# A decoder layer: new stage orders, three hidden buffers, a last expert taken tile by tile, and other dummy products

## What was changed

PE now runs "warm 6" ahead of the four "kv 0" stages, and once more before "flag"; VectorE's "csplit early" and "flag" move forward. In the later stages "warm" issues half as many products, of the rounded projection weights (128x128 by 128x256, float32r), and two "warm 8" are new: before "maxima 0 1" and before "probs 1 0 0". The hidden tiles have three buffers in place of two, "in" runs two tasks ahead of "out", and END_LEAD is 7. The last three tasks' "out" are done tile by tile in "tail", with a bank for each tile of the last result, and VectorE takes it in "last" steps. ScalarE's and VectorE's orders are adapted.

```diff
-END_LEAD = 6
+END_LEAD = 7
 FINISH_PARTS = 6
+TAIL = 3
...
-q 0, kv 0 0, kv 0 1, kv 0 2, kv 0 3, warm 6, turn xnT 1, count, sum 0, context early, linear 0, kv 1 0, flag,
+q 0, warm 6, kv 0 0, kv 0 1, kv 0 2, kv 0 3, turn xnT 1, count, sum 0, context early, linear 0, kv 1 0, warm 6, flag,
...
-enter 1, q 0, kv 0 0, kv 0 1, kv 0 2, kv 0 3, least, sum 0, split xnT 1, linear 0, csplit early, kv 1 0, flag,
+enter 1, q 0, kv 0 0, kv 0 1, kv 0 2, kv 0 3, least, sum 0, split xnT 1, csplit early, linear 0, flag, kv 1 0,
...
-maxima 0 0, qturn 0 2, qturn 0 3, warm 6, maxima 0 1, maxima 0 2, q 1, sum 1, maxima 0 3, qturn2 0 0, qturn2 0 1,
...
+maxima 0 0, qturn 0 2, qturn 0 3, warm 6, warm 8, maxima 0 1, maxima 0 2, q 1, sum 1, maxima 0 3, qturn2 0 0,
...
+warm 8, probs 1 0 0, norm 0 1, probs 1 0 1, values 1 0 0, maxima 2 1, qturn2 2 0, qturn 2 3, probs 1 1 0, maxima 2 2,
...
-    out, finish = [("in", 0)], []
+    out, finish = [("in", 0), ("in", 1)], []
     for n, (u, b) in enumerate(TASKS):
-        out += [("in", n + 1)] if n + 1 < len(TASKS) else []
+        if n >= len(TASKS) - TAIL:
+            break
+        out += [("in", n + 2)]
+        out += [("in", n + 3)] if n + 3 == len(TASKS) - 1 else []
+
         out += [("out", n)] + finish[0:1]
         finish = finish[1:]
         e, k = UNITS[u]
@@ -171,7 +177,8 @@
             out.append(("add", e, b))
         if u == NU - 1:
             finish = finish + [("finish", b, part) for part in range(FINISH_PARTS)]
-    return out + finish
+    return out + finish + [("tail",)] + [("last", part) for part in range(4)]
...
-    HHI = qtf[:, 0:1024].rearrange("p (r t) -> p r t", r=2)
-    HLO = qtf[:, 1024:2048].rearrange("p (r t) -> p r t", r=2)
-    HLOW = m["mterm"][:, 0:2 * S].rearrange("p (r t) -> p r t", r=2)
-    HID = m["xtf"][:, 0, :, :]
+    mqf = m["mq"][1].rearrange("p i h k -> p (i h k)")
+    HHI = [qtf[:, 0:S], qtf[:, S:2 * S], mqf[:, 0:S]]
+    HLO = [qtf[:, 2 * S:3 * S], qtf[:, 3 * S:4 * S], mqf[:, S:2 * S]]
+    HLOW = [m["mterm"][:, 0:S], m["mterm"][:, S:2 * S], share[:, S:2 * S]]
+    HID = [m["xtf"][:, 0, 0, :], m["xtf"][:, 0, 1, :], share[:, 0:S]]
+    NHID = len(HID)
...
+    def y_bank(e, b, i):
+
+        if (e, b) == (E_ - 1, B - 1):
+            return banks[4 + i][:, 0:D]
+        t = NT * b + i
+        return banks[4 + t // 2][:, (t % 2) * D:(t % 2 + 1) * D]
...
-                    if n >= 2:
-
-                        act.wait_ge(s["h_split"], n - 1)
-                    act.activation(HID[:, n % 2, :], bank("h", n)[:, :], ACT.Relu).then_inc(s["act_emptied"], 1)
+                    if n >= NHID:
+
+                        act.wait_ge(s["h_split"], n - NHID + 1)
+                    elif n == NHID - 1:
+
+                        filled(act, "st", 2 if K == 2 else 2 * B - 1, 1, K - 1, 3)
+                    act.activation(HID[n % NHID], bank("h", n)[:, :], ACT.Relu).then_inc(s["act_emptied"], 1)
                     emptied(act, "h", n)
-                    if n >= 2:
-
-                        act.wait_ge(s["y_step"], 2 * (n - 1))
+                    if n >= NHID:
+
+                        act.wait_ge(s["y_step"], 2 * (n - NHID + 1))
+                    elif n == NHID - 1:
+
+                        filled(act, "qT2", 2 * B - 1, NT - 1)
                     else:
 
                         filled(act, "st", 2 if K == 2 else 2 * B - 1, 1, K - 1, 3)
-                    act.activation(HHI[:, n % 2, :], HID[:, n % 2, :], ACT.Square).then_inc(s["h_high"], 1)
+                    act.activation(HHI[n % NHID], HID[n % NHID], ACT.Square).then_inc(s["h_high"], 1)
...
+                def last_rows(part):
+
+                    if part < 3:
+                        statistics(B - 1, lambda i: gather_rows(E_ - 1, B - 1, i), ([0, 1], [2], [3])[part], each=True)
+                    else:
+                        roots()
+                        apply_roots(m["xr"], m["xr"], B - 1, s["out_ready"])
...
+            def keep_warm_dense(steps, into):
+
+                pe.wait_ge(s["w_split"], PIECE["wp"])
+                for _ in range(steps // 2):
+                    pe.matmul(banks[into][:, 0:D], m["wpH"][:, 0, 0:P], m["wpH"][:, 0, :], start=True, stop=True)
...
+                    alone = (e, b) == (E_ - 1, B - 1)
                     for i in range(NT):
-                        t = NT * b + i
-                        y = banks[4 + t // 2][:, (t % 2) * D:(t % 2 + 1) * D]
-                        if k == 0 and e:
+                        if k == 0 and alone:
+
+                            if i < 2:
+                                pe.wait_ge(s["y_emptied"], y_read[e, 0] + 2 * i + 2)
+                            else:
+                                pe.wait_ge(s["y_emptied"], y_read[e - 1, b] + 2 * i - 2)
+                        elif k == 0 and e:
 
                             pe.wait_ge(s["y_emptied"], y_read[e - 1, b] + 2 * (i // 2) + 2)
-                        for p, (x_, y_) in enumerate((("H", "H"), ("H", "L"), ("L", "H"))):
-
-                            ins = pe.matmul(y, {"H": HHI, "L": HLO}[x_][:, n % 2, i * P:(i + 1) * P],
-                                            expert_weights(y_, u)[:, D:2 * D],
-                                            start=(k == 0 and p == 0 and t % 2 == 0),
-                                            stop=(k == LAST[e] and p == 2), skip_group_check=True)
+                        ins = y_rows(n, i)
...
+                def y_rows(n, i):
+                    u, b = TASKS[n]
+                    e, k = UNITS[u]
+                    alone = (e, b) == (E_ - 1, B - 1)
+                    for p, (x_, y_) in enumerate((("H", "H"), ("H", "L"), ("L", "H"))):
+                        ins = pe.matmul(y_bank(e, b, i), {"H": HHI, "L": HLO}[x_][n % NHID][:, i * P:(i + 1) * P],
+                                        expert_weights(y_, u)[:, D:2 * D],
+                                        start=(k == 0 and p == 0 and (alone or i % 2 == 0)),
+                                        stop=(k == LAST[e] and p == 2), skip_group_check=True)
+                    return ins
+
+                def tail_rows():
+
+                    n = len(TASKS) - 1
+                    for i in range(2):
+                        pe.wait_ge(s["h_split"], n)
+                        y_rows(n - 2, i)
+                        y_rows(n - 1, i)
+                    pe.wait_ge(s["h_split"], n + 1)
+                    for i in range(NT):
+                        if i >= 2:
+                            y_rows(n - 2, i)
+                            y_rows(n - 1, i)
+                        y_rows(n, i).then_inc(s["y_step"], 1)
```

More of the change, by code:

```diff
@@ L108 @@
 kv 1 2, keys 0 0, turn x1T 0, keys 0 1, query 0, kturn 0 0, kv 1 3, kturn 0 1, qturn 0 0, warm 6, qturn 0 1,
-maxima 0 0, qturn 0 2, qturn 0 3, warm 6, maxima 0 1, maxima 0 2, q 1, sum 1, maxima 0 3, qturn2 0 0, qturn2 0 1,
-linear 1, context 1 0, qturn2 0 2, qturn2 0 3, turn aoT 1, attended 1, probs 0 0 0, values 0 0 0, qturn 1 0,
-keys 1 0, qturn 1 1, qturn 1 2, qturn 1 3, maxima 1 0, kturn 1 0, probs 0 0 1, maxima 1 1, probs 0 1 0, turn x1T 1,
-values 0 0 1, maxima 1 2, qturn2 1 0, qturn2 1 1, keys 1 1, probs 0 1 1, values 0 1 0, maxima 1 3, query 1, norm 0 0,
@@ L113 @@
[L113 to L117, removed]
@@ L118 @@
-qturn2 3 3, norm 2 0, values 2 1 0, probs 3 0 0, values 2 1 1, probs 3 0 1, values 3 0 0, norm 2 1, turn x2T 0,
-probs 3 1 0, values 3 0 1, route 0, experts 1, probs 3 1 1, values 3 1 0, experts 2, values 3 1 1, norm 3 0,
-norm 3 1, experts 3, turn oxT 1, experts 2, project 1, experts 6, experts 3, turn x2T 1, experts 1, route 1, experts 4"""
+maxima 0 0, qturn 0 2, qturn 0 3, warm 6, warm 8, maxima 0 1, maxima 0 2, q 1, sum 1, maxima 0 3, qturn2 0 0,
+qturn2 0 1, linear 1, context 1 0, qturn2 0 2, qturn2 0 3, turn aoT 1, attended 1, probs 0 0 0, values 0 0 0,
@@ new lines @@
+qturn 1 0, keys 1 0, qturn 1 1, qturn 1 2, qturn 1 3, maxima 1 0, kturn 1 0, probs 0 0 1, maxima 1 1, probs 0 1 0,
+turn x1T 1, values 0 0 1, maxima 1 2, qturn2 1 0, qturn2 1 1, keys 1 1, probs 0 1 1, values 0 1 0, maxima 1 3,
+query 1, norm 0 0, kturn 1 1, qturn2 1 2, qturn2 1 3, values 0 1 1, qturn 2 0, qturn 2 1, qturn 2 2, maxima 2 0,
+warm 8, probs 1 0 0, norm 0 1, probs 1 0 1, values 1 0 0, maxima 2 1, qturn2 2 0, qturn 2 3, probs 1 1 0, maxima 2 2,
+values 1 0 1, qturn2 2 1, probs 1 1 1, values 1 1 0, maxima 2 3, qturn 3 0, qturn2 2 2, qturn 3 1, values 1 1 1,
@@ new lines @@
+qturn2 2 3, qturn 3 2, norm 1 0, probs 2 0 0, maxima 3 0, probs 2 0 1, norm 1 1, qturn 3 3, qturn2 3 0, maxima 3 1,
+turn oxT 0, values 2 0 0, probs 2 1 0, values 2 0 1, maxima 3 2, probs 2 1 1, qturn2 3 1, maxima 3 3, project 0,
+qturn2 3 2, qturn2 3 3, norm 2 0, values 2 1 0, probs 3 0 0, values 2 1 1, probs 3 0 1, values 3 0 0, norm 2 1,
+turn x2T 0, probs 3 1 0, values 3 0 1, route 0, experts 1, probs 3 1 1, values 3 1 0, experts 2, values 3 1 1,
```

(57 more changed lines are left out.)

## The program it belongs to

```python
# linear attention, with q and k through elu + 1
x = layernorm(x + attn(x))          # attn: layer norm, Wqkv, k^T v, q (k^T v) / (q sum k), Wout, + x
# softmax cross attention over the context; masked keys are -inf
x = layernorm(x + xattn(x, ctx, ctx, mask))
# 8 experts: 4 of width 256, 4 of width 512; top 2 of sigmoid(x @ router)
h = square(relu(einsum('td,edw->tew', x, W1)))
y = einsum('tew,ewd->ted', h, W2)
x = layernorm(x + einsum('ted,te->td', y, combine))
```

## Where the time went without the edit

| what | value |
|---|---|
| median of 3 runs | 310.78 us (310.46 to 311.13) |
| profiled execution | 310.91 us, span 309.1 us |
| mean granted TensorE clock | 0.976 |
| busy share PE / VectorE (DVE) / ScalarE (ACT) / GpSimd (POOL) | 91% / 76% / 49% / 26% |
| gather of one row tile, L1388 | 476 ns |
| statistics of one row tile, L1038 | 416 ns |
| expert "out" product, L1772 | 282 to 285 ns each; twelve in 1.43 us on the chain at 293.65 us |
| from the end of the last "out" products at 299.60 us on the chain to the first gather of the last expert | 300.03 us, 0.4 us later |

### Profiler output for the unedited kernel

One profiled execution on the slowest core, in us unless ns is written; L12 is line 12 of the kernel. 1 busy time (PEld: TensorE's weight loads), 2 busy tenths in 40 slices (PEclk: granted clock), 3 DMA queues, 4 the chain that ended last, 5 costly groups with the idle time before them and its releaser, 6 DMA issues.

```text
span 309.1 us, 5458 instructions
## 1 busy us (share of the span) xinstructions
PE 282.0 (91%) x1897; PEld 226.7 (73%) x1897; DVE 234.5 (76%) x600; ACT 151.6 (49%) x279; POOL 81.2 (26%) x110
## 2 busy tenths in 40 slices
PE   4998988989999799999999999999999999999770
PEld 4787776775757455574679788888898899989660
DVE  5988767787988487896498997788577477467975
ACT  3585425343654878849742354344344344434330
POOL 4023372003777944000000003445234241000000
PEclk9999999799879999999999999999999999999997
DMA  6952400000040131100000000221211000000022
GB/s 179 309 160 35 139 0 2 0 0 3 20 140 13 32 106 34 37 1 2 0 0 2 0 3 0 68 71 34 62 44 34 2 0 4 0 0 2 1 72 73
DMA packets 18868, 13.02 MB, mean 42 GB/s; under 512 B 3857, under 2 KB 18705, under 8 KB 18705
## 3 DMA queue, kind: packets, MB, share of 16 engines
q1 hardware_dynamic: 18832, 12.60, 14.0%
HBM read 11.54 MB, written 1.05 MB: 41 GB/s over the span
## 4 chain that ended last, share of the span: by engine, by line
PE 68%; DVE 21%; issue 4%; POOL 2%; ACT 2%; DMA 1%; SPq 0%; DVEq 0%; POOLq 0%; ACTq 0%
PE bank L1467 28%; PE bank L1772 20%; DVE mx L1285 4%; PE bank L1702 4%; PE bank L1673 3%; PE bank L1655 3%; PE bank L1486 3%; PE bank L1610 2%; DVE xr L1388 2%; DVE st L1038 2%; DVE xr L1069 2%; PE bank L1538 2%; PE bank L1741 1%; DVE mterm L1371 1%; DVE xr L1195 1%
## 5 line engine op out<-in xcount | busy, mean ns | idle before, releaser
L971 ACT ACTIVATE xtf<-bank 128x512 f32<-128x512 f32 x48 | 28.7, 599 | 78.1 <-PE bank L1467 78.1
L1371 DVE TENSOR_TENSOR mterm<-xtf 128x512 f32<-128x512 f32 x48 | 35.7, 745 | 35.9 <-ACT xtf L971 35.7
L1285 DVE TENSOR_REDUCE mx<-bank 128x2 f32<-128x512 f32 x64 | 39.7, 684 | 10.3 <-PE bank L1655 10.3
L1772 PE MATMUL bank<-weH,qt 128*128 128x256 f32 x192 | 38.7, 285 | 1.0 <-DVE qt L1376 0.7
L1376 DVE TENSOR_TENSOR qt<-mterm,qt 128x512 fp32r<-128x512 f32 x48 | 34.6, 720 | 1.7
L1772 PEld LDWEIGHTS bank<-weH,qt 128*128 128x128 f32 x192 | 31.4, 190 | 3.3 <-DVE qt L1376 1.8
L979 ACT ACTIVATE qt<-xtf 128x512 fp32r<-128x512 f32 x48 | 30.4, 633 | 1.5
L726 POOL CAST weH<-raw 128x512 fp32r<-128x512 f32 x12 | 9.2, 770 | 81.9 <-PE bank L1772 81.9
L1772 PE MATMUL bank<-weL,qt 128*128 128x256 f32 x96 | 27.1, 282 | 0.0
L1388 DVE SCALAR_TENSOR_TENSOR xr<-bank,comb,xr 128x256 f32<-128x256 f32 x64 | 26.6, 476 | 0.5 <-PE bank L1772 0.4
L951 ACT ACTIVATE pr<-bank 128x512 f32<-128x512 f32 x32 | 16.6, 612 | 6.3 <-PE bank L1673 6.1
(11 more groups left out here) (229 smaller groups left out, 679.6 us busy)
## 6 DMA issues: line engine op xcount, KB each, us to landing
raw<-in_L_ffn_w SPq DMA_DIRECT2D x48, 128.0 KB, 2.2
xr<-in_x SPq DMA_DIRECT2D x8, 128.0 KB, 3.1
mterm<-in_mask_Bx1xSxS_bk SPq DMA_DIRECT2D x1, 1024.0 KB, 6.8
out<-xr SPq DMA_DIRECT2D x4, 256.0 KB, 2.2
raw<-in_L_attn_Wqkv SPq DMA_DIRECT2D x3, 256.0 KB, 3.3
cx<-in_ctx SPq DMA_DIRECT2D x2, 256.0 KB, 6.1
raw<-in_L_xattn_Wk SPq DMA_DIRECT2D x2, 128.0 KB, 6.2
raw<-in_L_xattn_Wv SPq DMA_DIRECT2D x2, 128.0 KB, 6.7
```

What stands on the lines that cost most here:

```text
L971: act.activation(HID[:, n % 2, :], bank("h", n)[:, :], ACT.Relu).then_inc(s["act_emptied"], 1)
L1285: dve.tensor_reduce(m["mx"][:, i, first:first + 3:2, 0], bank("smax", j, i, n)[:, :].rearrange("p (h k) -> p h k", h=2), AX.X, ALU.max).th ...
L1371: chain(dve.tensor_tensor(HLOW[:, n % 2, :], HID[:, n % 2, :], HID[:, n % 2, :], ALU.mult))
L1772: ins = pe.matmul(y, {"H": HHI, "L": HLO}[x_][:, n % 2, i * P:(i + 1) * P], expert_weights(y_, u)[:, D:2 * D], start=(k == 0 and p == 0 an ...
```

## A guess before measuring

TensorE bounds the end stage until its last product, then VectorE alone; in the attention stage they take turns. From 310.8 us, 3 for the end and 1.1 for the clock come off: about 306.7 us, range 303.8 to 309.6.

## On the chip

The kernel now needs 0.77% less time.

The changed kernel took 309.11 us (median of 21 runs) against 311.12 us of the kernel before beside it. The ratio of the comparison is 0.9923, 95% interval 0.9905 to 0.9942: some 2.4 us faster, with 1.8 to 3.0 us as bounds. Its times lie apart by their mean granted clock: nine executions at 0.974 or 0.975 took 307.03 to 308.03 us, ten at 0.968 or 0.969 took 308.63 to 310.11 us. The profiled one, at 307.32 us with a span of 305.5 us and a clock of 0.974, is one of the quick ones, so it shows 3.6 us less than the profile before, more than the medians do. Medians here are of all executions, and the ratios leave out the most disturbed ones, so the two need not agree exactly.

What follows compares the result with a forecast made beforehand.

Steps and rivals of the forecast that it cites:

- The end: In the last 20 us and behind the last product: fewer TensorE waits and shorter VectorE work, about 3 us gained.
- TensorE's waits in the last 20 us: Waits of 1.6 us for gathered rows and 0.7 us for a hidden tile vanish: up to 2.3 us.
- VectorE's work behind the last product: Gathering and statistics after TensorE's last product, done tile by tile, leave about 1.5 us of 2.44: some 0.8 us gained.
- the hand-over: In the sum for VectorE's tile-by-tile work after the last product: 0.4 us, to be taken off as before.
- the term of the clock: Attention stage, stretch at 0.65 clock: denser dummy products just before may keep full clock, six chances in ten, about 1.1 us.
- the new first-stage orders: First stage: they only swap which VectorE work comes last before the same transposes, so zero effect.
- The way to the other side: Strongest case for slower: a further low-clock stretch and an end bringing only 1.5 us, 312.3 us; chance of slower 0.05.
- a further stretch at low clock: The shifted start makes the clock fall in a further stretch of six microseconds, costing 3 us.
- a collision of half 0's finish with the last tiles: At the end, the first half's finish collides with the last hidden tiles, so the end brings only 1.5 us.

Runs made afterwards that it cites:

- the attention part alone: The kernel before with only the new first-stage orders, the dense dummy products and both added "warm 8": 311.04 us, ratio 1.0003.
- the expert part alone: The changed kernel with first-stage orders and dummy products set back to those of the kernel before: 308.77 us, ratio 0.9924.

## Afterwards

### Why the prediction was right on the side and the range, and too large by 1.7 us

The forecast was 306.7 us, 4.1 us less than before, and the measured gain is 2.4 us.

**The main cause of the gain is the expert stage and its end.** With that part alone the kernel took 308.77 us against 311.7 us, ratio 0.9924 (0.9883 to 0.9964); the whole change has 0.9923 (0.9905 to 0.9942); with the other part alone it took 311.04 us, ratio 1.0003 (0.9967 to 1.0040). In the two profiles, nothing is won up to 180 us and 3.6 us behind it.

**The end, forecast at 3.0 us, was right in its mechanism, but the sum came out near by luck: two of its terms were too large, and one was missing.** The forecast had 2.3 us of TensorE's waits in the last 20 us. They fell from 2.3 to 0.5 us, so 1.8 us: the wait of 1.6 us for gathered rows went, and the one for the last hidden tiles only shrank from 0.7 to 0.5 us. VectorE's gathering of four tiles (1.66 us from 289.84 us), which no longer holds up a bank, now holds up the low half: ScalarE had squared that tile at 290.91 us, and VectorE began its low half at 291.42. The forecast had 0.8 us for VectorE's work behind the last product, with 1.5 us left until the last statistics. Measured were 1.9 us (297.46 to 299.37) against 2.4 before, because VectorE was still normalising half 0 until 295.4 us when tile 0 was ready at 294.94: 0.5 us gained. Another 0.2 us came from taking the last mean and variance tile by tile, which the forecast had put as unchanged; together 0.7 us (6.0 to 5.3). The forecast's 1.5 us is 4 x 0.90 less 21 x 0.12 *plus* 0.4 us for the hand-over, where its words take the 0.4 off; from 2.44 it would be a gain of 0.9 and not 0.8 us.

**The missing term is what the third buffer and the earlier "in" do before the end.** With two buffers, seven groups of twelve "out" products between 194 and 240 us took 1.51 to 1.69 us in place of 1.43, 1.2 us together, each starting 0.05 to 0.08 us after VectorE had finished its low half. All six profiles with three buffers have none of them, also without the tile-by-tile tail or with the lead at 6, and the kernel with the attention part alone, which has two buffers, has seven again (1.2 us). Waits 1.8, these groups 1.2 and VectorE 0.7 make 3.7 us, against the 3.6 us by which the two profiles differ behind 180 us. In the medians the part shows as 2.4 us, with 1.1 to 3.7 us as bounds.

**Three steps of the change make the end.** The buffers with the earlier "in" are the first. Without the tile-by-tile tail, VectorE is alone for 6.05 us in place of 5.3 and TensorE waits 1.26 us for gathered rows in place of 0.48 for its last tiles: 1.5 us together. With the lead of half 0 at 6 tasks in place of 7, TensorE waits for no gathered rows either, but the finish of half 0 runs further into the last gathers and VectorE ends 6.3 us behind the last product: 1.0 us more. These two figures are each from one pair of profiles. The forecast had counted on the buffers for TensorE's waits and on the tail for VectorE alone, and saw no use in the lead.

**The step that failed is the term of the clock, forecast at 1.1 us.** The forecast said that dense dummy products right before a stretch at 0.65 clock keep the clock there with six chances in ten, and that this shortens the kernel. In the changed kernel's profile the clock there was indeed full, but 24 products near 132 us then ran at about half clock and took 4.56 us in place of 3.05, and the lead of 0.95 us was gone. A kernel with none of the new dummy products also had a full clock near 55 us and a fall near 132 us; and the changed kernel with only the first-stage orders put back, which has all the dense products, fell to 0.68 from 56 to 60 us. All five profiles with full clock from 56 to 60 us have a fall further on that the kernel before doesn't have. So one profile was read as if the places of its falls belonged to the kernel; they belong to the execution as well.

**Also wrong: the new first-stage orders cost nothing.** The forecast said zero. With the new orders the transposes of x1 start at 39.62 to 40.17 us in five profiles, with those of before at 39.15 to 39.26 us in three. Two profiles whose clock fell in the same places, with and without the attention part, lie 1.0 us apart from there to the end (302.77 against 301.78 us), the one with it behind. The executions at one clock point the same way: at 0.981 or 0.982 the kernel before took 309.36 to 309.69 us (three), with the attention part alone 309.96 to 310.93 (five); at 0.974 before 309.64 and 309.88, with the attention part alone 310.62 and 311.14. With the expert part in the kernel the ranges overlap: at 0.974 or 0.975, 306.25 and 307.37 us without the attention part, 307.03 to 308.03 with it (on another chip), and at 0.974 307.59 with only the first-stage orders put back. How much of the 1.0 us reaches the end in a usual execution stays open.

**The way to the other side** was told as a further stretch at low clock and a collision of half 0's finish with the last tiles. The further stretch came, at 1.5 us and not 3. The collision came too, at some 0.5 us with the lead at 7 tasks and some 1.5 us with the lead set back to 6.

**What stays open.** Why the clock falls where it does in one execution and not in another; whether the dense products raise its mean (with the attention part alone, 9 of 12 executions had 0.974 or more, of the kernel before 7 of 26, of the changed kernel 9 of 21, so the numbers don't agree among each other). That the comparison gives 2.4 us where the two profiles differ by 3.6 is in part a matter of which execution was profiled: that of the changed kernel is one of nine at 0.974 or 0.975, and the ten at 0.968 or 0.969 took 308.63 to 310.11 us; the rest is open, and the interval of the expert part alone reaches to 3.7 us. Not measured by themselves were the third buffer, the adapted orders of ScalarE and VectorE in the expert stage, and each of the two new "warm 8".

### What to carry to other kernels

At the end of a kernel, look at what the second engine still owes when the first one has its last work: finish the last results tile by tile, each in a bank of its own, with work of earlier tasks put between as cover, and move other finishing work out of that time. Look also for groups of products that take a little longer than their like with no wait listed: here seven of them hid 1.2 us, and a further buffer took them away. Do not price a low-clock stretch from a single profile: list the mean granted clock beside each time over ten or more executions first. Compare candidates at equal clock as well, with several executions each: one mean clock still leaves room, as the kernel before took 310.78 to 312.72 us at 0.967 on one chip.

### What the runs showed of the hardware

One kernel on one core, alone, has times that follow its mean granted clock: the kernel before took 309.36 to 309.69 us at 0.981 or 0.982, 310.61 to 311.84 at 0.971 or 0.972, and 312.55 and 312.85 at 0.967. The mean clock doesn't fix the time alone: on another chip the same kernel took 310.78 to 312.72 us at 0.967. The stretches alternate between full clock (1.00, 2.4 GHz) and half (0.50, 1.2 GHz), as in the window from 84 to 88 us, and before its falls the engine was not idle for long: TensorE was busy for 3.5 of 4 us from 80 to 84 us and for 3.6 of 4 us from 128 to 132 us, each time just ahead of a stretch at half clock or on its edge. With the same instructions up to there, the clock from 56 to 60 us was 0.65 in one execution and 1.00 in another. The Trainium skill, in "TensorE: Matmul & The Clock Gate", Part 1 (The HAM clock gate), says of the rise at a kernel's start that the number of products still run at the lower level differs from run to run of the same kernel. The falls in the middle of this kernel differ between executions in the same way.

Dummy products did not keep the clock here. In the changed kernel with only the first-stage orders put back, ten dense products ran at full clock from 49.10 and 51.38 us on, and the clock from 56 to 60 us was 0.68. With the attention part alone, four dense products at 103.63 us stood right before real products and already ran at half clock, and the window from 104 to 108 us stayed at 0.50.
